# GpSimd's row gathers held to the pace of TensorE: two added waits in every supertile

## The edit

In supertile s, from s = 4 on, GpSimd waits before its fourth gather (j = 3) until TensorE has done the turns of supertile s-4, and before its seventh (j = 6) until TensorE has done that supertile's products. The last, short supertile (s = 390) has no such waits. The two thresholds are carried in registers, increased by one per supertile.

```diff
+BEHIND = 4
...
             for s in range(RING):
                 pool.wait_ge(idx_in[s], 16)
-                gather(s, J)
...
+                for j in range(J):
+                    if j == 3 and s >= BEHIND:
+                        pool.wait_ge(tr[1], s - BEHIND + 2)
+                    if j == 6 and s >= BEHIND:
+                        pool.wait_ge(agg_done, s - BEHIND + 3)
+                    gather(s, j)
+            arrived = pool.alloc_register("arrived")
+            turned = pool.alloc_register("turned")
+            pool.reg_mov(turned, RING - BEHIND + 2)
+            summed = pool.alloc_register("summed")
+            pool.reg_mov(summed, RING - BEHIND + 3)
+            with pool.Fori(1, TURNS) as k:
+                pool.reg_mov(arrived, 16 * k + 16)
+                indices = pool.snap(arrived)
+                for s in range(RING):
+                    pool.wait_ge(pool_step, 2)
+                    pool.wait_ge(idx_in[s], indices)
+
+                    pool.wait_ge(v_free[s], k)
+                    for j in range(J):
+                        if j == 3:
+                            pool.wait_ge(pool_step, 2)
+                            pool.wait_ge(v_free[s], k)
+                            pool.wait_ge(tr[1], turned)
+                        if j == 6:
+                            pool.wait_ge(pool_step, 2)
+                            pool.wait_ge(v_free[s], k)
+                            pool.wait_ge(agg_done, summed)
+                        gather(s, j)
+                    pool.reg_add(turned, turned, 1)
+                    pool.reg_add(summed, summed, 1)
             pool.wait_ge(idx_in[0], 16 * TURNS + 16)
             pool.wait_ge(v_free[0], TURNS)
-            gather(0, JL)
+            for j in range(JL):
+                gather(0, j)
```

More of the change, by code:

```diff
@@ L365, in _, with gather @@
             nc.gpsimd.iota(wcol_i[:, :], pattern=[[1, NB + 1]], base=0, channel_multiplier=0).then_inc(consts, 1)
[L367 to L370, removed]
+            def gather(s, j):
+                nc.gpsimd.indirect_dma_start(Vx[:, s, j, 1:XW], None, x[:, :],
+                                             bass.IndirectOffsetOnAxis(ap=srcs[:, s, j:j + 1], axis=0)).then_inc(h_in[s], 16)
```

## The computation

```python
h_src = nfeats[src]
h_dst = nfeats[dst]
z_att = jnp.concatenate([h_src, h_dst, efeats], axis=-1)
e = leaky_relu(z_att @ W_attn + b_attn, negative_slope=0.01)[:, 0]
m = jnp.concatenate([h_src, efeats], axis=-1) @ W_ne
ex = jnp.exp(e - segment_max(e, dst)[dst])
alpha = ex / segment_sum(ex, dst)[dst]
z = segment_sum(alpha[:, None] * m, dst)
out = relu(jnp.concatenate([nfeats, z], axis=-1) @ W_out)
# x = layernorm(x + out)
```

## The kernel as it stood

| | |
|---|---|
| median of 3 runs | 4007.42 us (4006.08 to 4009.73) |
| profiled execution | 4006.68 us, span 4004.9 us |
| GpSimd busy | 2962.5 us (74%), 3133 instructions |
| VectorE busy | 2837.6 us (71%) |
| TensorE busy (matmul) | 2256.0 us (56%) |
| ScalarE busy | 2054.6 us (51%) |
| first and last gather start | 4.63 us, 3917.40 us |

### Profiler output for the unedited kernel

How to read it: one execution, slowest core, us unless ns; L and a number is a source line. 1 busy time by engine, 2 the same in 40 slices (tenths; PEclk the granted TensorE clock), 3 DMA queues, 4 the chain that set the end, 5 groups by cost and what they waited for, 6 DMA issues and landing times.

```text
span 4004.9 us, 47761 instructions
## 1 busy us (share of the span) xinstructions
PE 2256.0 (56%) x9821; PEld 1991.6 (50%) x9822; DVE 2837.6 (71%) x5650; ACT 2054.6 (51%) x3433; POOL 2962.5 (74%) x3133
## 2 busy tenths in 40 slices
PE   2656566655555555555555555555555555555556
PEld 1555555544544544454454444444444444544456
DVE  7777777767676667666666677666666666666677
ACT  2555555545555545554554555555545554555456
POOL 7777777777777777777777777777777777777771
PEclk9565655656565666655656665665655665566557
DMA  6555555655555555555555555555555555555552
GB/s 163 162 167 158 158 162 162 176 158 158 159 158 158 158 158 158 157 159 157 158 159 157 158 158 159 156 160 155 161 157 157 159 159 154 160 156 161 156 149 68
DMA packets 409355, 627.16 MB, mean 157 GB/s; under 512 B 208412, under 2 KB 208796, under 8 KB 409332
## 3 DMA queue, kind: packets, MB, share of 16 engines
q1 hardware_dynamic: 296260, 519.51, 41.4%
q0 software_dynamic: 100000, 102.60, 13.7%
q10 hardware_dynamic: 13072, 4.80, 0.6%
HBM read 621.58 MB, written 4.81 MB: 156 GB/s over the span
## 4 chain that ended last, share of the span: by engine, by line
POOL 73%; issue 24%; DVE 1%; POOLq 1%; PE 1%; ACT 0%; DMA 0%; DVEq 0%; ACTq 0%
POOL V L369 73%; POOLq L384 0%; PE psE L904 0%; POOLq L377 0%; PE psT L897 0%; DVE y L796 0%; DVE y L773 0%; DVE mean L786 0%; DMA V<-in_x_dram,srcs 0%; DVE y L793 0%; PE psG L839 0%; DVE prod L780 0%; DVE var L777 0%; DMA srcs<-in_src_dram 0%; ACT e L516 0%
## 5 line engine op out<-in xcount | busy, mean ns | idle before, releaser
L369 POOL DMA_INDIRECT V<-in_x_dram,srcs x3125 | 2961.6, 948 | 955.0 <-issue 952.1
L839 PE MATMUL psG<-V,pT 128*128 128x130 f32 x6250 | 1455.4, 425 | 383.3 <-DVE psS L658 382.5
L839 PEld LDWEIGHTS psG<-V,pT 128*128 128x128 f32 x6250 | 1349.3, 327 | 529.2 <-DVE psS L658 526.1
L832 PE MATMUL psT<-ident,e 128*128 128x128 f32 x3125 | 721.9, 405 | 1234.3 <-DVE e L653 1158.8
L442 ACT COPY pT<-psT 128x512 f32<-128x512 f32 x784 | 452.2, 585 | 1559.6 <-PE psT L832 1559.2
L832 PEld LDWEIGHTS psT<-ident,e 128*128 128x128 f32 x3125 | 575.1, 216 | 1338.1 <-DVE e L653 1256.0
L588 DVE TENSOR_TENSOR prod<-V,psM 128x512 f32<-128x512 f32 x782 | 502.5, 684 | 552.8 <-DMA V<-in_x_dram,srcs 534.7
L653 DVE TENSOR_TENSOR e<-zb,psE 128x1024 f32<-128x1024 f32 x392 | 478.7, 1221 | 257.8 <-DVE u L593 162.1
L700 DVE CUSTOM_DVE_ANT_0 um<-ubc,psS 128x1024 f32<-128x1024 f32 x391 | 477.6, 1221 | 88.8 <-ACT psS L455 88.7
L593 DVE TENSOR_REDUCE u<-prod 128x8 f32<-128x1024 f32 x391 | 477.0, 1220 | 13.5
L463 ACT ACTIVATE psE<-um,ebias 128x1024 f32<-128x1024 f32 x391 | 437.2, 1118 | 12.8
(11 more groups left out here) (96 smaller groups left out, 573.0 us busy)
## 6 DMA issues: line engine op xcount, KB each, us to landing
ubc<-scores SPq DMA_DIRECT2D x391, 512.0 KB
dbc<-in_dst_dram SPq DMA_DIRECT2D x390, 512.0 KB, 4.4
V<-in_edge_attr_dram SPq DMA_DIRECT2D x390, 256.0 KB
V<-in_x_dram,srcs POOLq DMA_INDIRECT x3125
srcs<-in_src_dram SPq DMA_DIRECT2D x390, 4.0 KB
scores<-u SPq DMA_DIRECT2D x390, 4.0 KB
out_dram<-y SPq DMA_DIRECT2D x12, 256.0 KB
xt<-in_x_dram ACTq DMA_DIRECT2D x6, 448.0 KB, 14.6
```

The source lines that it names most:

```text
L369: nc.gpsimd.indirect_dma_start(Vx[:, s, j, 1:XW], None, x[:, :], bass.IndirectOffsetOnAxis(ap=srcs[:, s, j:j + 1], axis=0)).then_inc(h_in[ ...
L832: last = nc.tensor.transpose(psT[:, i, (j - 4 * i) * P:(j - 4 * i + 1) * P], e1[:, 0:n * P].rearrange("q (p j) -> q j p", j=n)[:, j, :], i ...
L839: last = nc.tensor.matmul(psG[:, 0:AW], pT[:, i, (j - 4 * i) * P:(j - 4 * i + 1) * P], V[:, LEADIN + s * SLOT + XW * j:LEADIN + s * SLOT + ...
```

## Expected

The prediction took GpSimd's gathers and the gaps between them to bound the kernel. It added 24.8 us of standing still at the start and an estimated 4 us for late landings, forecasting 4036 us, range 4029 to 4056 us.

## Measured

The kernel now needs 1.2% more time.

| | before | after |
|---|---|---|
| median | 4008.36 us (4006.08 to 4009.73, 6 runs) | 4054.63 us (4053.46 to 4063.38, 6 runs) |
| ratio to before, over the runs (the two medians alone give 1.0115) | | 1.0121, 95% interval 1.0108 to 1.0134 |
| profiled execution, span | 4006.68 us, 4004.9 us | 4054.66 us, 4052.8 us |
| GpSimd: busy with gathers | 2961.6 us | 2959.8 us |
| GpSimd: idle before gathers | 955.0 us | 1005.0 us |

The account below looks back on a forecast made before the run.

Parts of the forecast that it names:

- the bound: Whole run: GpSimd sets the end; 3125 gathers of 948 ns with 305 ns of gap make 3917 of 4005 us.
- the start: Supertile 4: GpSimd stands still 24.0 us before gather 4 and 0.8 us before gather 7, 24.8 us in sum.
- the late products: After the start: late landings delay VectorE's pick and use up the thin slack in some supertiles; 4 us added, an estimate.
- a stop is paid in full: From the first gather on: every microsecond GpSimd stands still comes out at the end, unless other work had waited anyway.
- a wait that is met in time is free: At the held gathers: added waits themselves cost nothing; a supertile's first gather has three already and no wider gap.
- after that the waits should mostly be met: After supertile 4: turns end 2.7 us before gather 4, products 1.9 us before gather 7, read at supertile 200.
- late landings of the gathered rows: After the start: gathered rows landing late delay VectorE's pick, using up slack in some supertiles; the reason for 4 us.

## Review

### Why the prediction was right on the bound and the start, and wrong on the late products

**The main cause of the outcome.** The kernel became slower, 4054.63 us after 4008.36 us, because GpSimd was made to stand still. Its 3125 gathers, with an ordinary gap of 0.305 us between them, fill 3917 of 4005 us before the change, and it has no spare time in which to win a stop back. Its idle time before gathers rose from 955.0 to 1005.0 us, 50.0 us, while the span rose by 47.9 us. In the profile 23.9 us of it are the stops at the start, in supertile 4. Another 17.8 us lie at the heads of seven loop turns (a loop turn is one round of the engines' loops, ten supertiles): 15.7 us at six heads where TensorE and ScalarE also begin on extra work, products of pairs of node blocks with half of the output weights (the pairs for y, 49 of them in the first 70 supertiles), and 2.1 us at the head after them. Some 8 us are spread over the rest. With the waits in the first ten supertiles alone the kernel took 4028.76 us, with those from supertile 80 on alone 4013.16 us, against 4007.19 us of the kernel before on that chip: 21.6 and 6.0 us, which leaves 18.7 us for the stretch between.

**Right: what bounds the kernel, and that a stop is paid in full.** The prediction said that every microsecond GpSimd stands still comes out at the end. Over the kernel after the change and four variants the idle time added before the gathers (50.0, 22.3, 7.0, 12.7 and 34.9 us) and the time added (46.3, 21.6, 6.0, 12.4 and 35.4 us) stay within 4 us of each other.

**Right: the start.** It said 24.0 us at gather 4 of supertile 4, which waits for TensorE's transposes (the turns) of supertile 0, and 0.8 us more at gather 7, which waits for that supertile's products. The trace has 22.9 and 1.0 us. With the waits for five supertiles behind, not four, the first stop moved one supertile on and shrank to 11.6 and 0.9 us: a supertile's gathers, 8 x 1.25 = 10 us, came first, and the gather was let go 1 us earlier in that run.

**Right: a wait that is met in time is free.** With all of them in place but five supertiles behind, no gather after that one supertile waited longer than the ordinary gap of 0.305 us, and the kernel took 12.4 us more than before, which the 11.6 and 0.9 us there account for.

**Wrong: the term for late products, 4 us as an estimate with no row behind its size; it measured about 26 us** (50.0 us of idle time less the 23.9 us at the start). The step that failed is "after that the waits should mostly be met", with its slack of 2.7 us before gather 4 and 1.9 us before gather 7. Both slacks were read in the middle of the run, at supertile 200, and were taken for the whole of it. From supertile 80 on they do nearly cover what comes: 13 stops, 6.7 us in sum. In the first 70 supertiles there was nothing like them. In the kernel before, gather 7 of supertile 54 started at 554.62 us, and the products that it would now wait for ended at 567.58 us, 13 us later: in that whole stretch GpSimd was ahead of the point where the waits hold it. This lead covered one pass of VectorE near the head of each loop turn, which took 12.8 us on average there, against GpSimd's 10.0 us for a supertile. The stop at the start used the lead up: with the waits in the first ten supertiles alone, gather 7 of supertile 54, which nothing held there, started only 2.2 us before those products ended. With the waits in the loop as well each head came through to GpSimd, 2.4 to 2.9 us in six loop turns and 2.1 us in the seventh. With the pairs for y left out, all stops between 100 and 800 us fell from 18.0 to 5.0 us; with one more supertile of distance they vanished.

The reason that the prediction gave for its 4 us, late landings of the gathered rows, was not the one either. At the six heads VectorE began on a supertile's rows 4.9 us on average after the record of their last gather had ended, against 4.5 us in the supertiles 100 to 200; what was longer was the way from there to the end of the products, 14.9 us against 11.0 us. There a pair starts behind a pause of TensorE of 3.4 to 3.5 us, ScalarE waits for the pair and VectorE for ScalarE. The pairs ahead of which no such pause lies held nothing up by more than 0.3 us, and with the pairs left out TensorE still paused 3.2 to 3.3 us at the six heads, where the stops fell from 15.7 to 1.8 us. So it is the two together; no run takes the pause away.

The slacks were also read 0.8 us too long: at every stop in the loop the gather started 0.80 us after the end of what it waited for, so a slack of 1.9 us covers 1.1 us of lateness.

**The slack as a loop.** Two supertiles of GpSimd, 20.0 us, have to hold this round: gather 8 of supertile t is issued and its rows land, VectorE's product for t starts, then its next pick, TensorE's turns and its products of t - 2, and only then gather 7 of t + 2. In the supertiles 100 to 200 after the change it was, by the medians, 4.5 us from the end of the last gather's record to VectorE's product and 10.8 us from there to the end of the products; gathers 7 and 8 with their gaps add 2.2 us, and the start of the held gather 0.8 us. Together that is 18.3 us, 1.7 us of slack. At the head of a loop turn with pairs the first two parts alone came to 19.8 us on average; with the 2.2 and 0.8 us the round is 22.8 us, 2.8 us over, and the stops there were 2.6 us on average. The 4.5 us stand in no GpSimd record. The Trainium skill says so in "Perfetto Trace Analysis", section "DMA Instruction — SWDGE (GPSIMD)": the end that the profiler reports is when descriptors are written, not when the data have moved. The trace agrees that the data come later: VectorE sat idle 616.8 us in 359 waits for rows whose gathers' records had ended.

### What to carry to other kernels

An engine that sets the end and never pauses may be held back only by waits that are met before they are reached, in every stretch of the run. Here one supertile more of distance (10 us) took 34 us off what the waits cost (46.3 to 12.4 us), some 11 us of them at the start, and what was left was the stop at the start. When the slack of a new wait is read from a trace, read it in each stage, and first where the kernel does extra work or goes round a loop: the steady middle gave 1.9 us of slack where an earlier stage had -13 us. To see what a wait costs, take the idle time before the instruction less its ordinary gap, not the number of times that the wait is named as the releaser, and not its share of the chain.

### What the runs showed of the hardware that was not expected

At the head of a loop turn of ten supertiles engines pause without a wait that the profile shows. The rows of the waits view after, and VectorE's and the pairs' before:

```profile
DVE e L674 <- issue: 93.7, 39, 2.5
PE psT L853 <- issue: 85.0, 28, 3.3
ACT nbias L474 <- issue: 61.0, 33, 2.4
PE psM L832 <- issue: 20.8, 6, 3.5
```

```profile
DVE e L653 <- issue: 93.7, 39, 2.5
PE psM L811 <- issue: 20.9, 6, 3.5
```

VectorE pauses 39 times by 2.4 us, once per loop turn; TensorE six times by 3.5 us before the first pair of a loop turn and, in its second loop, 26 times by 3.2 to 3.3 us before its turns; ScalarE by 1.8 us for the most part. At these places the engines branch back and load the next ten supertiles' counts into registers, VectorE 20 of them and the others 10 each; which of the two takes the time, no run here tells apart. All 13 stops left from supertile 80 on lie in supertiles whose number ends in 3 (113, 163, 193, ...): they wait for the last supertile of a loop turn, the one whose pick stands behind VectorE's pause.

A gather that has to wait starts 0.27 us after the end of what it waits for in supertile 4, and 0.80 us after it at every stop in the loop. In supertile 4 one wait with a fixed threshold stands in front of the gather; in the loop there are three, the last with its threshold in a register. Which of these makes the 0.5 us of difference, no run here tells apart.
